# Looping TensorE's program over the pairs of a row, with four slots of split W instead of five

## The edit

TensorE's instructions for a pair move into a function. For a row of eight pairs or more, the pairs left over after division by four are written out first, and the others run in a hardware loop, four pairs a turn, in which the values of the waits are worked out from the turn's number. Shorter rows stay written out. The slots of split W are four, so that a turn uses each slot once; ScalarE and GpSimd then prepare W three pairs ahead of the pair at which their programs stand, where it was four.

```diff
-SPLIT_SLOTS = 5
+
+SPLIT_SLOTS = 4
@@ def _(pe):
-            for q in range(PAIRS):
+            def product(q, first, turns=0):
+
                 r = plan.row_of[q]
                 hi, lo, prods = w_hi[q % SPLIT_SLOTS], w_lo[q % SPLIT_SLOTS], prod_ps[q % 2]
-                pe.wait_ge(w_split, q + 1)
+                pe.wait_ge(w_split, turns * SPLIT_SLOTS + (q + 1))
                 for b in range(NB):
                     g = NB * r + b
                     if q >= 2 and b % PER_HALF == 0:
 
-                        pe.wait_ge(piece_done, HALVES * (q - 2) + b // PER_HALF + 1)
-                    if q == plan.first[r]:
+                        pe.wait_ge(piece_done, turns * (HALVES * SPLIT_SLOTS) + (HALVES * (q - 2) + b // PER_HALF + 1))
+                    if first:
...
+            for r in range(ROWS):
+
+                q, end = plan.first[r], plan.last[r] + 1
+                turns, alone = divmod(end - q, SPLIT_SLOTS)
+                if turns < 2:
+                    turns, alone = 0, end - q
+                for p in range(q, q + alone):
+                    product(p, p == q)
+                if turns:
+                    with pe.Fori(0, turns) as turn:
+                        for p in range(q + alone, q + alone + SPLIT_SLOTS):
+                            product(p, p == q, turn)
```

## The program it belongs to

```python
pairs = np.array(list(itertools.combinations(range(F), 2)), dtype=np.int32)   # F = 24, 276 pairs
pi, pj = (pairs[:, 0], pairs[:, 1])
xi = x[:, pi, :]                                 # x: 2048 x 24 x 128 f32
xj = x[:, pj, :]
p = jnp.einsum('bpe,pef->bpf', xi, W) * xj       # W: 276 x 128 x 128 f32
```

## The kernel as it stood

| what | before |
|---|---|
| time, median of 3 runs (lowest to highest) | 816.81 us (816.53 to 817.52) |
| the profiled execution's time, its span | 816.59 us, 814.7 us |
| TensorE matmul busy | 768.9 us (94%), 3312 matmuls |
| VectorE busy | 687.6 us (84%) |
| ScalarE, GpSimd busy | 163.2 us, 266.3 us |
| granted TensorE clock, mean | 0.987 of full speed |
| DMA moved | 337.46 MB, mean 414 GB/s; 289.41 MB of it written |
| chain that ended last | TensorE 59%, DMA 31%, VectorE 6%, issue 1% |

### One profiled run, no edit

One profiled execution on the slowest core, in us unless ns is written; L12 is line 12 of the kernel. 1 busy time (PEld: TensorE's weight loads), 2 busy tenths in 40 slices (PEclk: granted clock), 3 DMA queues, 4 the chain that ended last, 5 costly groups with the idle time before them and its releaser, 6 DMA issues.

```text
span 814.7 us, 9242 instructions
## 1 busy us (share of the span) xinstructions
PE 768.9 (94%) x3312; PEld 624.3 (77%) x3312; DVE 687.6 (84%) x587; ACT 163.2 (20%) x409; POOL 266.3 (33%) x379
## 2 busy tenths in 40 slices
PE   6999999999999989979989898999999999999994
PEld 4888888888888768767777676778888888888883
DVE  3999999899998868868777786899999999999894
ACT  5322222212221111202211222131221212212200
POOL 6643333323332231313313332342332333223310
PEclk9999999999999989999999999999999999999998
DMA  8999999999999999999999999999999999999997
GB/s 344 427 430 426 426 430 428 428 429 425 427 429 426 431 426 426 430 426 416 407 402 401 406 401 366 393 387 409 411 429 426 418 425 429 415 425 432 427 421 309
DMA packets 37773, 337.46 MB, mean 414 GB/s; under 512 B 4192, under 2 KB 4192, under 8 KB 14048
## 3 DMA queue, kind: packets, MB, share of 16 engines
q1 hardware_dynamic: 25488, 299.64, 87.0%
q10 hardware_dynamic: 12240, 37.23, 12.3%
HBM read 47.45 MB, written 289.41 MB: 413 GB/s over the span
## 4 chain that ended last, share of the span: by engine, by line
PE 59%; DMA 31%; DVE 6%; issue 1%; POOL 1%; ACT 0%; DVEq 0%
DMA out_dram<-pages 31%; PE prod_ps L287 20%; PE prod_ps L288 20%; PE prod_ps L289 20%; DVE pages L384 5%; DMA pages<-x_dram 0%; DVE x_lo L359 0%; POOL x_lo L251 0%; POOL w_lo L243 0%; DVE pages L389 0%; ACT x_hi L328 0%; DVEq L161 0%
## 5 line engine op out<-in xcount | busy, mean ns | idle before, releaser
L384 DVE TENSOR_TENSOR pages<-prod_ps,pages 128x1024 f32<-128x1024 f32 x550 | 646.5, 1217 | 88.7 <-DMA out_dram<-pages 64.5
L287 PE MATMUL prod_ps<-x_hi,w_hi 128*128 128x512 f32 x1104 | 436.5, 395 | 34.2 <-DVE pages L384 20.0
L288 PE MATMUL prod_ps<-x_lo,w_hi 128*128 128x512 f32 x1104 | 433.4, 393 | 0.0
L289 PE MATMUL prod_ps<-x_hi,w_lo 128*128 128x512 f32 x1104 | 433.2, 392 | 0.0
L243 POOL TENSOR_TENSOR w_lo<-w_sb,w_hi 128x128 fp32r<-128x128 f32 x276 | 131.7, 478 | 492.7 <-ACT w_hi L315 492.7
L287 PEld LDWEIGHTS prod_ps<-x_hi,w_hi 128*128 128x128 f32 x1104 | 209.3, 190 | 92.0 <-issue 32.4
L289 PEld LDWEIGHTS prod_ps<-x_hi,w_lo 128*128 128x128 f32 x1104 | 209.3, 190 | 44.5
L288 PEld LDWEIGHTS prod_ps<-x_lo,w_hi 128*128 128x128 f32 x1104 | 209.6, 190 | 41.9
L315 ACT CAST w_hi<-w_sb 128x128 fp32r<-128x128 f32 x276 | 82.2, 299 | 598.2 <-PE prod_ps L289 596.2
L251 POOL TENSOR_TENSOR x_lo<-pages,x_hi 128x512 fp32r<-128x512 f32 x99 | 136.0, 1376 | 31.2 <-ACT x_hi L328 28.0
L328 ACT CAST x_hi<-pages 128x512 fp32r<-128x512 f32 x132 | 81.8, 622 | 27.6 <-PE prod_ps L289 14.0
## 6 DMA issues: line engine op xcount, KB each, us to landing
out_dram<-pages SPq DMA_DIRECT2D x117, 2048.0 KB, 18.9
out_dram<-pages SPq DMA_DIRECT2D x41, 1024.0 KB, 12.1
pages<-x_dram ACTq DMA_DIRECT2D x19, 1024.0 KB, 11.8
w_sb<-w_dram ACTq DMA_DIRECT2D x66, 256.0 KB, 9.8
pages<-x_dram SPq DMA_DIRECT2D x8, 1024.0 KB, 15.2
pages<-x_dram SPq DMA_DIRECT2D x4, 256.0 KB, 4.0
out_dram<-pages SPq DMA_DIRECT2D x4, 256.0 KB, 9.4
w_sb<-w_dram SPq DMA_DIRECT2D x3, 256.0 KB, 5.4
```

The costliest lines, as they stand in the source:

```text
L287: nc.tensor.matmul(prods[:, cols(b)], hi[:], x_hi[g % X_SLOTS][:], start=True, stop=False)
L288: nc.tensor.matmul(prods[:, cols(b)], hi[:], x_lo[g % X_SLOTS][:], start=False, stop=False)
L289: nc.tensor.matmul(prods[:, cols(b)], lo[:], x_hi[g % X_SLOTS][:], start=False, stop=True).then_inc(prod_ready, 1)
L384: nc.vector.tensor_tensor(page[k][:, half], prod_ps[q % 2][:, half], src[:, half], ALU.mult).then_inc(piece_done, 1)
```

## A guess before measuring

Stores were taken to set the pace for most of the run. TensorE loses about 28 us net; 9 us of it falls in 600 to 800 us, less about 5 us of store queue: +3 to +4 us, 820.5 us, range 811 to 838.

## On the chip

Change in run time: +0.22%.

The changed kernel takes 818.16 us (median of 14 runs, 817.58 to 819.10), the kernel before, timed beside it, 816.47 us (14 runs, 815.26 to 817.78). The ratio is 1.0022, with a 95% interval of 1.0014 to 1.0031: 1.7 to 1.8 us slower.

A forecast was written before the change was run, and what follows sets the result against it.

The forecast's parts named there:

- the 36 us that it counted for code to be fetched again after jumps back: TensorE's loops: 15 of 30 jumps back each cost two 1.2 us stalls for a packet fetched again, 36 us lost.
- the register work in the loop's waits: TensorE's looped pairs: computing wait values from the turn's number was put at nothing.
- 27 stalls of 1.2 us are the fetches of 27 instruction packets: TensorE's written-out program: 27 stalls, 32.4 us, without a visible cause, were read as fetches of 27 16 KB packets.
- the 13 us forecast as saved: TensorE's straight-line code: with 156 pairs written, packet crossings fall to about 16, saving 13 us of stalls.
- the 28 us that TensorE was to lose in all: TensorE over the whole run: net loss of about 28 us, mostly absorbed by the store queue where pages limit.
- The lost slot of split W: Split W's lead falls by a pair (2.7 us); its 5.1 us of waits may grow by some 5 us.
- lost TensorE time is absorbed where stores set the pace: Most of the run: stores still queued partly absorb TensorE stalls, and stalls saved are largely lost to the same queue.
- The 9 us of extra stall forecast for 600 to 800 us: TensorE, busy all the time from 600 to 800 us, takes a third of its net loss there: 9 us.
- the 4 us of loss made from them: Kernel's end: 9 us less about 5 us of store queue left gives +3 to +4 us.

## Afterwards

### Why the prediction was wrong

The forecast was 820.5 us, 3.7 us slower than before, in a range of 811 to 838 us. The kernel became slower and lies in the range, but by 1.0022 (818.16 us against 816.47 us), less than half of the loss that was forecast, and for another reason: the 36 us that it counted for code to be fetched again after jumps back did not come, and the cost that did come had no term. That the direction was right was luck.

- **The main cause is the register work in the loop's waits, which the prediction put at nothing.** In the written-out program each wait carries a fixed number; in a loop the number must be computed from the turn, and the wait compares with a register. With the loops written out turn by turn, so that nothing jumps back and only this register work is left (216 looped pairs with three such waits each, 648), the kernel took 817.74 us against 816.50 us for the kernel before, ratio 1.0015 (1.0006 to 1.0024): 1.2 us of the 1.7 us. With fixed waits and four slots written out it took 816.43 us, 1.0001 (0.9992 to 1.0010); with fixed waits in loops of one turn each, 817.10 us, 1.0003 (0.9994 to 1.0012).
- **Which part of the register work costs the time is not shown.** With 864 more register waits, still without a jump, the kernel took 819.04 us against 816.72 us, 1.0028 (1.0017 to 1.0040). But those waits brought 568 more instructions, about 1.9 ns for each, and 216 empty inner loops, without any register wait, cost nearly as much for each of their 1080 instructions (1.6 ns). Over all ten kernels timed the ratio rises with the number of instructions executed, so that number alone may be what counts.
- **"27 stalls of 1.2 us are the fetches of 27 instruction packets" was the first step that failed.** The equal counts were chance. After the change 16 packets are fetched, but the idle time of the weight loads from 60 to 790 us is 30.6 us under VectorE's name and 9.7 us under none, where it was 32.4 us under none and 5.1 us under GpSimd's. And the kernel with the register waits but no loop fetched 29 packets, more than before, and has the same two groups, 28.6 us under VectorE's name and 9.9 us under none. So most of these stalls were waits on the product buffer that the profile had not named, at nearly the same times in both kernels (2.46 us at 417.75 us before, 2.58 us at 417.87 us after); the one without a name that was followed up, 1.08 us up to 405.87 us in both, ended with VectorE's split of x. So the 13 us forecast as saved were not there to be saved. In place of the 28 us that TensorE was to lose in all, the idle time before its weight loads rose by 2.8 us.
- **The jumps back fetched no code again, by the count of packets.** The loss of 28 us for TensorE includes 36 us for 15 of the 30 jumps back, each with two stalls of 1.2 us for a packet fetched again. That term was the author's estimate, and no run shows it. 16 packets are fetched, which is about the written code once (156/276 of 27 packets is 15.3), and with 216 more jumps back there are 17. What a jump costs is small: 216 more of them, with their counting, took the kernel from 1.0023 to 1.0044, 8 ns each, so 30 make about 0.2 us, an estimate. That estimate and the 1.2 us of the register work leave some 0.3 us of the 1.7, well inside the intervals; the shares of jumps and of the shorter program are not settled.
- **The lost slot of split W, forecast at some 5 us of stalls, costs nothing that can be measured**: four slots in the written-out kernel gave 1.0001 (0.9992 to 1.0010). Its stalls under GpSimd's name grew from 5.1 to 11.2 us, but the unnamed ones shrank from 32.4 to 27.9 us.
- **That lost TensorE time is absorbed where stores set the pace is borne out by one execution.** With loops in the middle rows only, TensorE was 1.40 us late at 168 us against the written-out kernel with four slots, and 0.09 us late at 284 us. The 9 us of extra stall forecast for 600 to 800 us, and the 4 us of loss made from them, did not come: 443 matmuls from 600 to 700 us and 354 from 700 to 780 us in both kernels.
- **Where the time goes is shown only in part.** From 360 to 540 us the DMA moved 398 GB/s before and 394 GB/s in the changed kernel (392 in its second profiled execution), and the same as before, within 2 GB/s, from 100 to 360 us and from 600 to 780 us. But two executions of the changed code differ by 1.7 us in span (815.8 and 817.5 us), and kernels that are no slower also show 395 and 396 GB/s there in their one profile. And loops only outside the pairs of that stretch cost 1.0011 (1.0002 to 1.0020), as much as loops only inside it, 1.0009 (1.0000 to 1.0018). How the register work becomes lost time stays open: TensorE makes as many matmuls as before where it runs without a gap, and the one restart looked at after a stall came no later.

### What to carry to other kernels

Before a stall without a name is put down to instruction fetch, set the times of the stalls beside what the engine needs there; equal counts prove nothing, and a wait for a buffer can go unnamed, as the 2.46 us up to 417.75 us did here. The hardware loops on TensorE brought register work for every wait whose value follows the turn, and that work (0.15%, 1.2 us, for 648 waits) cost more than the jumps (an estimated 0.2 us for 30). For effects of 0.2%, repeated timings against the kernel before decide, and one profile can't: two executions of the changed code differed by 1.7 us in span.

### What was not expected of the hardware

Jumping back 30 times over four pairs fetched, by the count, no instruction packet again (16 packets for 156 pairs of code, against 27 for 276; 17 with 216 further jumps), and the further jumps, with their counting, cost about 8 ns each. Fetching eleven packets fewer gave nothing back that can be seen: the shorter program, with jumps and register waits together, was 0.0007 to 0.0008 above the long program with register waits alone, and their intervals overlap. The same stalls had no name in the profile of the kernel before (27 of them) and mostly VectorE's name in that of the changed kernel (10 without), where the waits compare with a register.
